# A three-stage transformer block: the second stage's output product in two fp16 halves, and smaller changes in the first stage

**Trace summary.** How to read it: one execution, slowest core, us unless ns; L and a number is a source line. 1 busy time by engine, 2 the same in 40 slices (tenths; PEclk the granted TensorE clock), 3 DMA queues, 4 the chain that set the end, 5 groups by cost and what they waited for, 6 DMA issues and landing times. The chain is left out here.

```text
span 4363.9 us, 62604 instructions
## 1 busy us (share of the span) xinstructions
PE 4080.0 (93%) x19148; PEld 2238.9 (51%) x19148; DVE 2450.1 (56%) x6098; ACT 1878.1 (43%) x4055; POOL 360.4 (8%) x289
## 2 busy tenths in 40 slices
PE   7999999999999999999994999997699999999998
PEld 3554555555555555555552444443355555555554
DVE  3534525435355254452545888885566666666665
ACT  2323424324244232332424766674245555545554
POOL 0000000000000000000001111212300000000000
PEclk9999999999999999999996999998799999999999
DMA  5113121031120311312103000001411111111110
GB/s 157 42 37 85 42 81 55 31 104 36 62 80 21 100 49 37 85 42 80 40 7 114 25 29 29 34 31 39 138 33 36 34 36 36 29 31 36 34 36 10
DMA packets 150608, 224.98 MB, mean 52 GB/s; under 512 B 8522, under 2 KB 77770, under 8 KB 149761
## 3 DMA queue, kind: packets, MB, share of 16 engines
q1 hardware_dynamic: 150401, 222.43, 16.8%
HBM read 178.96 MB, written 43.45 MB: 51 GB/s over the span
## 5 line engine op out<-in xcount | busy, mean ns | idle before, releaser
L1455 PE MATMUL b_o<-b_w_out,b_hT 128*128 128x512 f32 x800 | 353.8, 601 | 20.4 <-DVE b_y L1327 20.4
L792 PE MATMUL a_pj<-a_xT,a_wqo 128*128 128x400 f32 x1024 | 362.6, 506 | 6.8 <-issue 6.1
L828 PE MATMUL a_pj<-a_wv,a_cT 128*121 128x512 f32 x768 | 360.8, 592 | 0.0
L828 PE MATMUL a_pj<-a_wk,a_cT 128*121 128x512 f32 x768 | 354.6, 596 | 5.5 <-DMA a_kw<-in_L_xattn_kn_w_dram 5.5
L2141 PE MATMUL c_pj<-c_wvT,c_cT 128*121 128x512 f32 x768 | 352.2, 595 | 0.0
L896 PE MATMUL a_pj<-a_qo,a_wqo 128*128 128x400 f32 x1024 | 350.0, 500 | 0.7 <-DVE a_qo L597 0.7
L2138 PE MATMUL c_pj<-c_cT,c_wkT 128*128 128x361 f32 x1024 | 344.0, 474 | 0.0
L1133 ACT ACTIVATE b_sgn<-b_w_raw,b_nt 128x2048 bf16<-128x2048 f32 x150 | 299.9, 1999 | 51.7 <-DVE b_nt L1260 34.4
L357 ACT ACTIVATE a_qo<-a_pj,a_bqw,a_qw 128x400 f32<-128x400 f32 x128 | 87.5, 683 | 503.6 <-PE a_pj L792 503.6
L1779 ACT ACTIVATE c_p<-c_p,c_low 100x361 f32<-100x361 f32 x512 | 301.5, 592 | 5.7 <-DVE c_low L2019 5.3
L343 ACT COPY a_pT<-a_tb 121x384 f32<-121x384 f32 x256 | 122.3, 478 | 421.2 <-PE a_tb L872 419.7
(11 more groups left out here) (259 smaller groups left out, 6364.5 us busy)
## 6 DMA issues: line engine op xcount, KB each, us to landing
a_wqo<-in_L_xattn_Wq_dram SPq DMA_DIRECT2D x32, 1024.0 KB, 5.2
a_wqo<-in_L_xattn_Wo_dram SPq DMA_DIRECT2D x32, 1024.0 KB, 5.6
ctxT<-a_cT SPq DMA_DIRECT2D x32, 726.0 KB, 4.1
c_cT<-ctxT SPq DMA_DIRECT2D x32, 726.0 KB, 5.2
a_c_in<-in_ctx_dram SPq DMA_DIRECT2D x32, 484.0 KB
c_f_in<-in_L_ffn_factors_dram SPq DMA_DIRECT2D x8, 1024.0 KB, 5.6
a_c_in<-in_ctx_dram SPq DMA_DIRECT2D x32, 238.0 KB
a_x_in<-in_x_dram SPq DMA_DIRECT2D x8, 800.0 KB
```

What stands on the lines that cost most here:

```text
L792: last = nc.tensor.matmul(pj_bank(part, u)[:, 0:GT], wq_set(h // 4)[:, c, h % 4 * HD:(h % 4 + 1) * HD], xT[:, c, :], start=c == 0, stop=c ...
L828: last = nc.tensor.matmul(out, cT[:, jn % 2, c, e * EW:(e + 1) * EW], w[:, c, :], start=c == 0, stop=c == DC - 1)
L1455: mm = nc.tensor.matmul(ob[:], hT[:, m, :], w_out[:, m, :], start=m == 0, stop=m == NC_ - 1)
```

**Old kernel.**

| what | value |
|---|---|
| device time, median of 3 | 4366.9 us |
| the profiled execution | 4365.66 us, span 4363.9 us |
| PE busy | 4080.0 us (93%) |
| DVE busy | 2450.1 us (56%) |
| ACT busy | 1878.1 us (43%) |
| POOL busy | 360.4 us (8%) |
| stage b's tiles, 2400 to 2960 us | PE 516.14 us, DVE 460.77, ACT 389.97, POOL 104.67; granted clock 0.99 |
| output product of stage b, L1455 | 353.8 us of PE in 800 instructions |
| keys scaled by POOL, L301 | 97.1 us, 1039 ns each, 96 |

**Task.**

```python
x = x + xattn(layernorm(x), ctx)      # stage a: q, k, v projections; RMS norm of q and k; 16 heads, 4 key/value heads
x = x + ffn(layernorm(x))             # stage b
x = x + xattn_int8(layernorm(x), ctx) # stage c
x = x + mix(layernorm(x))             # stage c

def ffn(x, W_syn, b_syn, W_out, b_out, gamma, beta):      # 3200 rows of 512; N = 2048
    z = x @ ternary(W_syn).T + b_syn
    thresh = top_k(z, 204)[:, -1:]
    hidden = where(z >= thresh, relu(z), 0.0)
    out = hidden @ ternary(W_out).T + b_out               # ternary(W) has values -s, 0, +s
    return layernorm(x + out, gamma, beta)
```

**Change tried.** In stage a, POOL scales the first of the three key pieces and DVE the other two, right after it has made their inverse; PE waits for both. The first loads are reordered (`x_in` goes behind the key weights), the set-up of `c_in` to zero is cut to the rows that need it, and one broadcast on PE stands earlier in each group.

In stage b the output weights are kept in fp16. ACT scales the hidden block as it copies it out; POOL splits it into a high and a low fp16 half (`split_hidden`), and PE multiplies both halves, 32 fp16 matmuls in place of 16 fp32 products. On PE the output product of tile t-2 stands between the first and the second bank of z in tile t; before, that of t-1 stood at the end of tile t. POOL's work on the output is split in two parts around the splitting. The mean and the deviation from which the search starts come from two of the four banks. The scales for the halves are set once.

```diff
 # stage a
-            todo += only(ahead, ("cT", n, 2), ("cT", n, 3)) + [("V", j, 2)] + T_(0, 0, 1) + [("bc", 3)]
+            todo += only(ahead, ("cT", n, 2), ("cT", n, 3)) + [("V", j, 2), ("bc", 3)] + T_(0, 0, 1)
...
             def scale_keys(n):
                 pool.wait_ge(kss_set, n * (EN + 1) + (EN + 1))
-                for e in range(EN):
-                    last = nc.gpsimd.tensor_tensor(kb[:, e, :]..., k_ss[:, e, :]..., ALU.mult)
-                last.then_inc(kn_set, 1)
+                nc.gpsimd.tensor_tensor(kb[:, 0, :]..., k_ss[:, 0, :]..., ALU.mult).then_inc(kn_set, 1)
...
-            nc.vector.memset(c_in[:], 0.0).then_inc(pad_set, 1)
+            nc.vector.memset(c_in[96:EW, :, EN - 1, :], 0.0).then_inc(pad_set, 1)
...
             def key_inverse(n):
                 dve.wait_ge(ksq_set, n * (EN + 1) + (EN + 1))
                 nc.vector.reciprocal(k_ss[:], k_ss[:]).then_inc(kss_set, 1)
+                dve.wait_ge(kss_set, n * (EN + 1) + (EN + 1))
+                for e in range(1, EN):
+                    last = nc.vector.tensor_tensor(kb[:, e, :]..., k_ss[:, e, :]..., ALU.mult)
+                last.then_inc(kn_set, 1)
 # stage b, POOL
+            def split_hidden(t, n):
+                at = slice(n * 4, (n + 1) * 4)
+                if n == 0 and not (isinstance(t, int) and t == 0):
+                    pool.wait_ge(o_full, t)
+                hold(pool, hT_set, t * ZB + (n + 3), passed)
+                nc.gpsimd.tensor_copy(h_hi[:, at, :], hT[:, at, :]).then_inc(hhi_set, 1)
+                pool.wait_ge(hhi_set, t * ZB + (n + 1))
+                nc.gpsimd.tensor_tensor(h_lo[:, at, :], hT[:, at, :], h_hi[:, at, :], ALU.subtract).then_inc(hlo_set, 1)
+
             def tile(t, k, prev, prev2, more_z, more_ln):
                 if prev2:
-                    finish(t - 2)
+                    finish_first(t - 2)
+                if prev:
+                    for n in range(ZB):
+                        split_hidden(t - 1, n)
+                if prev2:
+                    finish_rest(t - 2)
 # ACT
             def evict_hidden(t, n):
                 act.wait_ge(hT_full, t * ZB + (n + 1))
-                nc.scalar.copy(hT[...], tb[n % 2][:]...).then_inc(hT_set, 1)
+                act.wait_ge(hlo_set, t * ZB + (n + 1))
+                nc.scalar.activation(hT[...], tb[n % 2][:]..., ACT.Identity, scale=h_up[:, 0:1]).then_inc(hT_set, 1)
 # DVE
+                if n >= ZSTAT:        # ZSTAT = 2, in evict_z after the eviction
+                    return
                 dve.wait_ge(z_free, t * ZB + (n + 1))
                 nc.vector.bn_stats(zstats[:, n, :], z[k][:, n * 512:(n + 1) * 512]).then_inc(zst_set, 1)
-                if n == ZB - 1:
+                if n == ZSTAT - 1:
 # PE
             def hidden_out(t):
                 pe.wait_ge(ob_free, t + 1)
                 for n in range(ZB):
-                    pe.wait_ge(hT_set, t * ZB + n + 3)
+                    pe.wait_ge(hlo_set, t * ZB + (n + 5))
                     for c in range(4):
                         m = n * 4 + c
-                        mm = nc.tensor.matmul(ob[:], hT[:, m, :], w_out[:, m, :], start=m == 0, stop=m == NC_ - 1)
+                        for half in (h_hi, h_lo):
+                            mm = nc.tensor.matmul(ob[:], half[:, m, :], w_out[:, m, :], start=..., stop=...)
...
             def tile(t, k, prev, prev2, more_z, more_ln):
                 if more_z:
                     hidden_in(t + 1, 0)
+                if prev2:
+                    hidden_out(t - 2)
+                if more_z:
                     hidden_in(t + 1, 1)
                 if prev:
                     count_bad(t - 1)
...
                 if prev:
                     hidden_turn(t - 1, 2)
                     hidden_turn(t - 1, 3)
-                    hidden_out(t - 1)
```

More of the change, by code:

```diff
@@ L160, in phase_a @@
         c_ld = [sem(f"c_ld{k}") for k in range(2)]
-        c_st, passed_sp = sem("c_st"), sem("passed_sp")
+        c_st = sem("c_st")
         r_ld, r_st, res_set = sem("r_ld"), sem("r_st"), sem("res_set")
@@ L206, in _ @@
         def _(sp):
-            sp.dma_start(x_in[:], x[0:GB].rearrange("b s d -> s b d")).then_inc(x_ld, 16)
             def load_context(b, k):
@@ L216, in store_context @@
                 for b in range(2):
-                    hold(sp, t_free[b], tn[b].at(part, g, ("cT", jn, 2 + b)) + 1, passed_sp)
-                hold(sp, c_st, 16 * n + 16, passed_sp)
+                    hold(sp, t_free[b], tn[b].at(part, g, ("cT", jn, 2 + b)) + 1, passed)
+                hold(sp, c_st, 16 * n + 16, passed)
                 sp.dma_start(ctxT[bass.ds(n, 1)].rearrange("o p c -> (o p) c"), cT[:, jn % 2].rearrange("p c e -> p (c e)")).then_inc(c_st, 16)
@@ L222, in load_residual @@
                 sp.dma_start(x_res[:], x[bass.ds(g * GB, GB)].rearrange("b s d -> s b d")).then_inc(r_ld, 16)
-            sp.wait_ge(pad_set, 2)
+            sp.wait_ge(pad_set, 1)
             load_context(0, 0)
@@ L227, in _ @@
                         (wv[:], Wv.rearrange("(c p) n -> p c n", p=P)), (bv_r[:], bv.partition_broadcast(EW)), (kw[:], column(kn_w, P)))
+            for dst, src in kv_loads[:2]:
+                sp.dma_start(dst, src).then_inc(kv_in, 16)
+            sp.dma_start(x_in[:], x[0:GB].rearrange("b s d -> s b d")).then_inc(x_ld, 16)
             q_loads = ((bq_c[:], column(bq, P)), (qw[:], column(qn_w, P)))
-            for loads, loaded in ((kv_loads, kv_in), (q_loads, q_in)):
+            for loads, loaded in ((kv_loads[2:], kv_in), (q_loads, q_in)):
                 for dst, src in loads:
@@ L299, in scale_keys @@
                 pool.wait_ge(kss_set, n * (EN + 1) + (EN + 1))
-                for e in range(EN):
-                    last = nc.gpsimd.tensor_tensor(kb[:, e, :].rearrange("p (h d) -> p h d", h=KV), kb[:, e, :].rearrange("p (h d) -> p h d", h=KV),
-                                                   k_ss[:, e, :].unsqueeze(2).to_broadcast([EW, KV, HD]), ALU.mult)
-                last.then_inc(kn_set, 1)
+                nc.gpsimd.tensor_tensor(kb[:, 0, :].rearrange("p (h d) -> p h d", h=KV), kb[:, 0, :].rearrange("p (h d) -> p h d", h=KV),
+                                        k_ss[:, 0, :].unsqueeze(2).to_broadcast([EW, KV, HD]), ALU.mult).then_inc(kn_set, 1)
             scale_keys(0)
@@ L536, in key_inverse @@
                 nc.vector.reciprocal(k_ss[:], k_ss[:]).then_inc(kss_set, 1)
+                dve.wait_ge(kss_set, n * (EN + 1) + (EN + 1))
+                for e in range(1, EN):
+                    last = nc.vector.tensor_tensor(kb[:, e, :].rearrange("p (h d) -> p h d", h=KV), kb[:, e, :].rearrange("p (h d) -> p h d", h=KV),
+                                                   k_ss[:, e, :].unsqueeze(2).to_broadcast([EW, KV, HD]), ALU.mult)
+                last.then_inc(kn_set, 1)
             def evict_value(part, g, jn, e, k):
@@ L834, in step @@
                     if i == 0:
-                        pe.wait_ge(kn_set, g * GB + (jn + 1) if part else 1)
+                        pe.wait_ge(kn_set, g * (2 * GB) + 2 * (jn + 1) if part else 2)
                     pe.wait_ge(t_free[b], tn[b].at(part, g, u))
@@ L942, in phase_b @@
     UP = 1024.0
+    TOP = 16384.0
     ZB = N // 512
+    ZSTAT = ZB // 2
     WCH = 4
@@ L953, in phase_b @@
         neg, tern = sb("neg", [P, NC_ * D], BF16), sb("tern", [P, NC_ * D], BF16)
-        w_syn, w_out = sb("w_syn", [P, DC, N], F16), sb("w_out", [P, NC_, D])
+        w_syn, w_out = sb("w_syn", [P, DC, N], F16), sb("w_out", [P, NC_, D], F16)
         syn_b, out_b, gam, bet = sb("syn_b", [P, N]), sb("out_b", [P, D]), sb("gam", [P, D]), sb("bet", [P, D])
@@ L960, in phase_b @@
         z_scale = sb("z_scale", [P, 1])
+        syn_top, top_t, h_up, h_down = sb("syn_top", [P, 1]), sb("top_t", [P, 1]), sb("h_up", [P, 1]), sb("h_down", [P, 1])
         x_in, xn = sb("x_in", [P, D]), sb("xn", [P, D])
@@ L967, in phase_b @@
         z = [w_raw[:, k * N:(k + 1) * N] for k in range(2)]
-        zstats, zmv, zsd = sb("zstats", [P, ZB, 6]), sb("zmv", [P, 2]), sb("zsd", [P, 1])
+        zstats, zmv, zsd = sb("zstats", [P, ZSTAT, 6]), sb("zmv", [P, 2]), sb("zsd", [P, 1])
         step_w, nt, sgn = sb("step_w", [P, 1]), sb("nt", [P, 1]), sb("sgn", [P, N], BF16)
@@ L977, in phase_b @@
         h, hT = sb("h", [P, N]), sb("hT", [P, NC_, P])
+        h_hi, h_lo = sb("h_hi", [P, NC_, P], F16), sb("h_lo", [P, NC_, P], F16)
         x_res, xr, xb2 = sb("x_res", [P, D]), sb("xr", [P, D]), sb("xb2", [P, D])
@@ L988, in phase_b @@
         x_ld, r_ld, y_st = sem("x_ld"), sem("r_ld"), sem("y_st")
-        passed, passed_sp = sem("passed"), sem("passed_sp")
+        passed = sem("passed")
         ln_a, mv_set, std_set, xn_set, xT_full, hi_set, lo_set = (sem(n) for n in (
@@ L994, in phase_b @@
             "t_set", "e_set", "nv_set", "v_set", "u_a", "thr_a", "bad_set", "bad_full", "flag_set"))
```

(70 more changed lines are left out.)

**Forecast.** Stage b was taken as bound before by two about equally long loops, PE's and DVE's, then by a new loop through PE's count. Sum: -28 - 3 + 39 + 5 = +13 us, 4380 us; range 4325 to 4420 us.

**Outcome.** New time over old: 1.0073, so slower.

The kernel after takes 4397.1 us (4395.72 to 4398.16, 4 runs) against 4365.53 us (4 runs): 1.0073 of the time before, 95% interval 1.0059 to 1.0086, 31.6 us slower. The profiled execution has a span of 4393.7 us, 29.8 more than before.

The account below looks back on a forecast made before the run.

Parts of the forecast that it names:

- Stage a's keys: Stage a: two of three key pieces scaled on DVE take most of PE's 42.2 us wait away, counted as -28 us.
- The first loads: Start of the kernel: the earlier first loads were to save 3 us.
- Little of TensorE's saved 7 us reaches the end: Stage b: PE loses 7 us of work per tile, but little reaches the end, as two loops were about equally long.
- The new loop: Stage b: low half, bank, output product, bank, count; +1.7 us per tile on 23 tiles, +39 us.
- the chain itself: Stage b's new loop: PE's 10.4 us from low half to count is 1 us more than DVE's path of about 9.4.
- The clock's term: Stage b's new loop: PE idles some 7 us, and 1.2 GHz for the loop's first part adds 1 to 2 us.
- The two statistics that went: Stage b: dropping two of DVE's statistics is worth little, as DVE then waits for ACT's tries.
- Scales and the longer end: Stage b: the scales and the longer chain at the stage's end cost +5 us.
- The other side: Stage b: clock stays at full speed, DVE's shorter path wins 0.5 us per tile; with stage a's gain near 4325 us.

**Why the prediction was right in its direction and wrong in some of its steps.**

The forecast was 4380 us, slower by about 13 us; measured were 31.6 us slower. The main cause is TensorE's clock. The change halves the output product of stage b in each tile, from 14.0 to 7.0 us, but TensorE's work was not the only thing that set the tile's length. What TensorE gets is 7.8 us of idle time per tile, in which its granted clock falls from 2.4 to 1.2 GHz. The next bank of z then takes 3.4 us in place of 1.7, and VectorE waits 1.7 to 2.1 us per tile for the count of bad rows that stands behind it (0.6 to 1.0 before). With the order of the change and 32 useless matmuls per tile in the idle time, the granted clock stayed at 1.00, VectorE's wait fell to 0.4 us and the kernel took 4361.7 us in place of 4397.1: 35.4 us, more than the whole loss.

Four kernels separate order and clock. The tile column is GpSimd's last operation, from the first tile to the last; the kernel before has 593.5 us.

| place of the fp16 output product | clock | time, us | 24 tiles, us |
|---|---|---|---|
| between two banks (the change) | lost | 4397.1 | 634.3 |
| between two banks | kept by 32 useless matmuls | 4361.7 | 602.2 |
| end of the tile (as before) | lost | 4380.0 | 619.3 |
| end of the tile | kept by 26 useless matmuls | 4367.4 | 601.5 |

With the clock kept the order makes no difference in the tiles. With the clock lost it decides what runs at 1.2 GHz: the bank ahead of the count, or the third bank and the turning of the hidden block behind it.

The Trainium skill, "TensorE: Matmul & The Clock Gate", "What's actually happening", says that the throttled state is the default and that activity releases it. This case's rows agree: granted clock 0.50 in the 3.7 us after the idle stretch, 0.99 in the next 5.8.

Step by step:

- **Stage a's keys, forecast -28 us.** Right in kind, too large: with stage a's loop alone changed the kernel took 4343.5 us against 4365.75, -22.2 us, and not all of that is the keys. TensorE's wait for the keys went from 42.2 to 25.6 us, 16.6 less; another 5.8 us are its wait for the first probabilities of a group (9.7 to 3.9). That run also has one broadcast on TensorE earlier, and which of the two changes shortened this second wait is open. Two things hold the wait for the keys at 25.6 us. VectorE's two products and GpSimd's one start together and take longer than alone: 2.14 us for VectorE's two, the slower 1.53 and the faster 0.69, and 1.54 us for GpSimd's one, which took 1.04 alone. And a second wait, for VectorE's next eviction (9.7 us in 28 times), came up behind the first.
- **The first loads, forecast -3 us.** This step failed, in sign. The first keys began at 29.6 us in place of 21.8, 7.8 us later, and 8.4 us came back when only the load of x went to the front again; the shorter set-up that stayed was worth about half a microsecond. The step counted when the loads are issued. It did not ask in which order the engines consume them: ScalarE and VectorE do the layer norm of x ahead of the context's evictions, so the load that was moved back was the first that is needed.
- **Little of TensorE's saved 7 us reaches the end.** Right, and more so than forecast: with the clock kept the tiles take 602.2 us against 593.5 before. Even then the halved product gains nothing in the tiles; they are 0.4 us longer each. What is on the path there is VectorE and the tries of ScalarE: TensorE waits for VectorE's flags and low half, and VectorE for ScalarE's try, 1.68 us per tile.
- **The new loop, forecast +1.7 us per tile, +39 us.** 40.8 us were measured. The sum came out by luck, for its split was wrong in two places that cancel. I gave 1 us per tile to the chain itself, 10.4 us on TensorE against 9.4 us on VectorE, and 1 to 2 us to the clock, of which the sum took 0.7. VectorE's 9.4 us were misread, they were 9.8; and at full clock the two are level after, since VectorE's way from the low half to the flags is 10.5 us after (2520.70 to 2531.19; 9.8 before, 2502.40 to 2512.23). The clock's term was the mis-sized one: 32.1 of the 40.8 us, 1.3 us per tile, went when the clock was kept. The other 8.7 us, 0.4 per tile, stay with it and are all that is left for the chain's 1 us.
- **The two statistics that went, forecast as worth little.** Wrong for the kernel after. Put back, they cost 35.3 us. VectorE does wait for ScalarE's try, as the forecast said, but the last of them stands behind that wait and ahead of the low half, and the low half now starts the loop that sets the tile. With them put back TensorE's idle time rose from 7.8 to 8.9 us, and the first matmuls of the output product behind it ran at 1.2 GHz too.
- **Scales and the longer end, forecast +5 us.** 2.7 us by the traces: stage b grew by 43.5 us, its 24 tiles by 40.8.
- **The other side, near 4325 us: full clock, and VectorE's shorter path wins 0.5 us per tile.** Not so either: with the clock kept the tiles were 0.4 us longer than before, and the kernel took 4361.7 us.

The parts as measured, -22.2 for stage a's loop, +7.8 for the start, +40.8 and +2.7 in stage b and +1.2 in stage c, add up to 30.3 us, where the profiled executions differ by 29.8. Of the 18.6 us by which the forecast of +13 fell short, 10.8 are the loads and 5.8 stage a's loop.

The 8.7 us that remain in the tiles with the clock kept have one visible part, which no run isolated: small operations of VectorE that take longer beside GpSimd's. The largest is VectorE's first threshold for the next tile, an operation on one column, beside GpSimd's last operation of a tile. In the timeline before:

```profile
2501.48 1.26 POOL L1077 TENSOR_TENSOR b_yo<-b_xr,b_xb 128x512 f32<-128x512 f32 x1
...
2502.62 0.15 DVE L1248 SCALAR_TENSOR_TENSOR b_nt<-b_zsd,b_zmv 128x1 f32<-128x1 f32 x1
```

And after:

```profile
2520.87 1.26 POOL L1090 TENSOR_TENSOR b_yo<-b_xr,b_xb 128x512 f32<-128x512 f32 x1
...
2521.27 0.88 DVE L1284 SCALAR_TENSOR_TENSOR b_nt<-b_zsd,b_zmv 128x1 f32<-128x1 f32 x1
```

Before, it started 0.12 us ahead of the end of GpSimd's operation and took 0.15 us; after, it starts 0.40 us behind that operation's start and ends at 2522.15, with GpSimd's at 2522.13. With the clock kept it takes 0.88 us too, as the mean of 19 tiles. It lies in VectorE's way from the low half to the flags, which grew by about as much (10.5 us against 9.8). Two other operations of VectorE on one column, with two inputs of SBUF, grew by 0.1 and 0.15 us per tile on average. What these add to the tile is open, since the statistics that went save something in the same stretch.

**What to carry to other kernels.**

Before work is taken off TensorE, ask whether it alone sets the loop's length; where it doesn't, the saved time becomes idle time, and the clock that this costs falls on the first work behind the gap, so look at what waits for that work. A cheap test is to fill the gap with matmuls whose result nobody reads: if the kernel gets faster, the clock is the price. Of all kernels measured here the fastest is the old one with stage a's loop alone changed, 4343.5 us: stage b's change did not pay even with the clock kept. And when loads are reordered, follow the order in which each engine consumes them, not only the order in which TensorE needs them.

**What the runs showed of the hardware that was not expected.**

- Useless work made the kernel 35.4 us faster (4397.1 to 4361.7 us). The price of the lost clock depends on where the gap lies: over 24 tiles 32.1 us (634.3 to 602.2) with the product between the banks, 17.8 us (619.3 to 601.5) with it at the tile's end, for idle stretches of 7.8 and 6.3 us. Over the whole kernel it was 35.4 and 12.6 us.
- A longer gap also slowed more of the work behind it: with 8.9 in place of 7.8 us of idle time, bank plus output product took 11.5 us in place of 10.4 (2493.45 to 2503.80).
- An operation of VectorE on a single column with two inputs of SBUF took 0.88 us in place of 0.15 beside an operation of GpSimd, and ended with it. With the statistics over all four banks another such operation fell into GpSimd's split and took 0.78 us in place of 0.25. The Trainium skill, "SBUF — State Buffer", "SBUF: two separate sides", says that the port pair that VectorE and GpSimd share is locked for a whole instruction, for VectorE also where it has two SBUF inputs and the GpSimd operation reads SBUF. The rows above agree, and so do the three key products, which start together: VectorE's two take 2.14 us and GpSimd's one 1.54, in place of 1.04 alone.
- GpSimd's split of a 128x512 block was cheap here: 0.65 us for the fp16 copy and 1.16 us for the difference, where its fp32 sums of that size take 1.26 us.
